# One row-logits pass of a graph kernel: a stored 0/1 mask, PSUM copied by ScalarE, 75 partitions, four rows per transfer

**Trace summary.** How to read it: one execution, slowest core, us unless ns; L and a number is a source line. 1 busy time by engine, 2 the same in 40 slices (tenths; PEclk the granted TensorE clock), 3 DMA queues, 4 the chain that set the end, 5 groups by cost and what they waited for, 6 DMA issues and landing times. The chain is left out here.

```text
span 5266.9 us, 121026 instructions
## 1 busy us (share of the span) xinstructions
PE 3324.1 (63%) x44777; PEld 2779.8 (53%) x44778; DVE 3567.6 (68%) x7913; ACT 1232.2 (23%) x1847; POOL 2169.3 (41%) x2082
## 2 busy tenths in 40 slices
PE   0554444333499746699766997769963666019991
PEld 0343333322399722599625996249963555018881
DVE  3479998873655359755497554975543999458885
ACT  0111111112266410366303663026630000000000
POOL 0677777761111110411204111131114777777772
PEclk9765555557799879799897998879985555559995
DMA  3458888880377529677496774977753777444441
GB/s 67 103 155 258 258 253 279 260 258 13 126 282 283 183 74 263 219 283 282 165 269 223 277 281 164 254 221 276 283 179 91 220 223 216 137 127 126 123 117 46
DMA packets 475102, 1042.52 MB, mean 198 GB/s; under 512 B 79929, under 2 KB 261647, under 8 KB 443800
## 3 DMA queue, kind: packets, MB, share of 16 engines
q1 hardware_dynamic: 390488, 885.19, 51.9%
q0 software_dynamic: 66368, 119.17, 9.1%
q10 hardware_dynamic: 17856, 32.51, 1.6%
HBM read 816.33 MB, written 225.20 MB: 198 GB/s over the span
## 5 line engine op out<-in xcount | busy, mean ns | idle before, releaser
L731 POOL DMA_INDIRECT rows<-table,idx_now x1568 | 1575.4, 1005 | 520.6 <-issue 454.1
L1378 DVE TENSOR_TENSOR me<-hi_hot,e 128x2000 bf16<-128x2000 bf16 x720 | 820.9, 1197 | 631.8 <-DMA hi_hot<-m_d 520.4
L1406 ACT COPY mix<-ps 128x500 f32<-128x500 f32 x960 | 950.9, 1154 | 711.8 <-PE ps L1438 710.3
L1438 PEld LDWEIGHTS ps<-me,lo_hot 128*128 128x128 bf16 x28800 | 776.6, 96 | 81.4 <-DVE me L1378 47.4
L1438 PE MATMUL ps<-me,lo_hot 128*128 128x50 bf16 x28800 | 783.1, 186 | 52.0 <-DVE me L1378 44.1
L1454 PE MATMUL ps<-mix,y 128*128 128x240 f32 x3000 | 646.0, 370 | 3.8 <-issue 3.8
L1454 PEld LDWEIGHTS ps<-mix,y 128*128 128x128 f32 x3000 | 557.4, 190 | 38.2 <-issue 4.8
L1501 POOL DMA_INDIRECT agg<-by_item,to_node x120 | 159.4, 1328 | 909.4 <-ACT by_item L1395 872.1
L1061 DVE TENSOR_SCALAR lo_hot<-iota_l,lo_s 128x128 bf16<-128x128 bf16 x2400 | 411.3, 286 | 0.0
L1207 PE MATMUL ps<-ident,rows 128*128 128x128 f32 x784 | 201.5, 408 | 325.2 <-DMA rows<-table,idx_now 324.9
L1849 DVE SCALAR_TENSOR_TENSOR prod<-hi_b,hi_p,ps 96x784 bf16<-96x784 bf16 x384 | 391.7, 1020 | 6.8 <-DMA hi_b<-hi_d 4.6
(11 more groups left out here) (406 smaller groups left out, 4670.1 us busy)
## 6 DMA issues: line engine op xcount, KB each, us to landing
lo_hot<-l_d SPq DMA_DIRECT2D x240, 1280.0 KB
hi_hot<-m_d SPq DMA_DIRECT2D x240, 500.0 KB
l_d<-lo_hot SPq DMA_DIRECT2D x120, 640.0 KB
lo_b<-lo_d SPq DMA_DIRECT2D x192, 392.0 KB, 6.2
hi_b<-hi_d SPq DMA_DIRECT2D x192, 294.0 KB, 5.1
scan_d<-back SPq DMA_DIRECT2D x196, 256.0 KB, 3.7
ahead<-rows ACTq DMA_DIRECT2D x124, 256.0 KB
early<-ahead SPq DMA_DIRECT2D x124, 256.0 KB
```

Source lines behind the costliest of these rows:

```text
L731: nc.gpsimd.indirect_dma_start(out=self.rows[:, t, :], out_offset=None, in_=table, in_offset=bass.IndirectOffsetOnAxis(ap=self.idx_now[:, ...
L1378: last = v.tensor_tensor(me[:, s, n], hi_hot[:, s], self.e3[:, n, ch * CI:(ch + 1) * CI].rearrange("p (n t) -> p n t", t=2).unsqueeze(2).t ...
L1406: nc.scalar.copy(mix[:, g % 2, :, :, b * BI:(b + 1) * BI].rearrange("p h r i -> p i h r"), ps[:, at:at + BI * HIREL].rearrange("p (i h r) ...
L1438: last = nc.tensor.matmul(ps[:, at:at + HIREL], lo_hot[:, s, item, :], me[:, s, part, item // 2, :, item % 2], start=part == 0, stop=part ...
```

**Timings so far.**

- median of 3 executions: 5270.24 us (5266.15 to 5280.96)
- profiled execution, its own time: 5268.7 us, span 5266.9 us
- VectorE busy, whole span: 3567.6 us (68%)
- TensorE busy, whole span: 3324.1 us (63%)
- ScalarE busy, whole span: 1232.2 us (23%)
- transfers, whole span: 1042.52 MB, mean 198 GB/s
- product of the rounds, VectorE, line 1849: 384 times, 391.7 us, 1020 ns each
- both TensorE multiplications of the rounds: lines 1874 and 1864, 768 instructions each
- a ScalarE copy from PSUM, 128x512 f32, line 1190: 585 ns
- VectorE multiplication, bf16, 128x2000, line 1378: 1197 ns

**Computes.**

```python
for l in range(L):                        # L = 3 rounds
    z, z_i = h @ W1[l], h @ W2[l]
    z_src, z_dst, t = z[src], z[dst], d @ W0[l]
    e = leaky_relu(concatenate([z_src, z_dst, t], axis=1) @ Wa[l])[:, 0]
    ...                                   # segment softmax of e over dst -> alpha
    h = relu(z_i + segment_sum(z_src * alpha[:, None], dst))
```

**Modification.** The high parts are compared once, ahead of the rounds, in the block that gathers the last rows of the first layer: eight broadcasts bring the high parts to four groups of 32 partitions, VectorE compares them with the partition's number, and eight transfers store 25 rows of 0/1 values to the new tensor `mask_d`. In each round the mask rows are loaded in place of the high parts, by three transfers of 25 partitions each, one per bf16 part. A transfer holds four rows of edges in place of two. ScalarE copies the picks from PSUM to bf16 in SBUF, and VectorE multiplies two bf16 operands in SBUF. The 96 partitions (three groups of 32, seven of them unused) become 75. Picks, copies and products have three buffers, and TensorE sums a row two rows behind.

```diff
 ROWS = 3
+RL = 4
+SEG = EP // 4
+PICKS = 3
...
+        self.mask_d = self.dram("mask_d", [NT, EP], BF16)
...
-                    self.split(link, uv[:, :, 0], [self.u96[:, n, 0:NT] for n in range(PARTS)], rest[:])
+                    self.split(link, uv[:, :, 0], [self.u75[:, n, :] for n in range(PARTS)], rest[:])
...
-        lo_b, hi_b = sb("lo_b", [P, ROWS, 2, J], BF16), sb("hi_b", [PARTS * HP, ROWS, 2, J], BF16)
-        lo_hot, prod = sb("lo_hot", [P, 2, J], BF16), sb("prod", [PARTS * HP, 2, 2, HALF], BF16)
+        PH = PARTS * NT
+        lo_b, hi_mask = sb("lo_b", [P, ROWS, RL, J], BF16), sb("hi_mask", [PH, ROWS, RL, J], BF16)
+        lo_hot, picked = sb("lo_hot", [P, PICKS, J], BF16), sb("picked", [PH, PICKS, J], BF16)
+        prod = sb("prod", [PH, PICKS, J], BF16)
         v_end, v_b, v_next = sb("v_end", [P, J]), sb("v_b", [P, J]), sb("v_next", [P, 1])
...
-        PH = PARTS * HP
-        stationary = self.u96[:].rearrange("p k h -> p (k h)")
-        picks = lambda p: ps[0:PH, (p % 2) * 2 * BANK:(p % 2 + 1) * 2 * BANK].rearrange("p (h c) -> p h c", h=2)[:, :, 0:HALF]
+        stationary = self.u75[:].rearrange("p k h -> p (k h)")
+        pick_bank = lambda p: (0, 2, 6)[p % PICKS]
+        picks = lambda p: ps[0:PH, pick_bank(p) * BANK:(pick_bank(p) + 2) * BANK].rearrange("p (h c) -> p h c", h=2)[:, :, 0:HALF]
         total = ps[:, 4 * BANK:6 * BANK].rearrange("p (h c) -> p h c", h=2)[:, :, 0:HALF]
-        row = lambda t, p, n: t.rearrange("(a n) -> a n", a=1)[:, p * J:(p + 2) * J].to_broadcast([n, 2 * J])
+        halves = lambda t: t.rearrange("p (h c) -> p h c", h=2)
         with nc.Block() as block:
             @block.sync
             def _(sp):
-                for q in range(P // 2):
-                    s = q % ROWS
+                for q in range(P // RL):
+                    s, c = q % ROWS, slice(RL * q * J, RL * (q + 1) * J)
                     if q >= ROWS:
-                        sp.wait_ge(self.hot_built.sem, hot0 + 2 * (q - ROWS + 1))
-                    sp.dma_start(lo_b[:, s].rearrange("p r j -> p (r j)"), row(self.lo_d, 2 * q, P)).then_inc(self.row_lo[s].sem, 16)
+                        sp.wait_ge(self.hot_built.sem, hot0 + RL * (q - ROWS + 1))
+                    sp.dma_start(lo_b[:, s].rearrange("p r j -> p (r j)"), self.lo_d.rearrange("(a n) -> a n", a=1)[:, c].to_broadcast(
+                        [P, RL * J])).then_inc(self.row_lo[s].sem, 16)
                     if q >= ROWS:
-                        sp.wait_ge(self.pick_read.sem, read0 + 2 * (q - ROWS + 1))
-                    sp.dma_start(hi_b[:, s].rearrange("p r j -> p (r j)"), row(self.hi_d, 2 * q, PH)).then_inc(self.row_hi[s].sem, 16)
+                        sp.wait_ge(self.pick_read.sem, read0 + RL * (q - ROWS + 1))
+                    for n in range(PARTS):
+                        sp.dma_start(hi_mask[n * NT:(n + 1) * NT, s].rearrange("p r j -> p (r j)"), self.mask_d[:, c]).then_inc(
+                            self.row_hi[s].sem, 16)
...
                 def hot(p):
-                    s = p // 2 % ROWS
-                    dve.wait_ge(self.row_lo[s].sem, lo0[s] + 16 * (p // 2 // ROWS + 1))
-                    if p >= 2:
-                        dve.wait_ge(self.picked.sem, picked0 + p - 1)
-                    v.tensor_scalar(lo_hot[:, p % 2, :], lo_b[:, s, p % 2, :], self.iota_p[:, 0:1], None, ALU.is_equal).then_inc(
+                    s = p // RL % ROWS
+                    dve.wait_ge(self.row_lo[s].sem, lo0[s] + 16 * (p // RL // ROWS + 1))
+                    if p >= PICKS:
+                        dve.wait_ge(self.picked.sem, picked0 + p - PICKS + 1)
+                    v.tensor_scalar(lo_hot[:, p % PICKS, :], lo_b[:, s, p % RL, :], self.iota_p[:, 0:1], None, ALU.is_equal).then_inc(
                         self.hot_built.sem, 1)
 
-                hot(0)
+                for p in range(PICKS):
+                    hot(p)
                 for p in range(P):
-                    if p + 1 < P:
-                        hot(p + 1)
-                    s = p // 2 % ROWS
-                    dve.wait_ge(self.row_hi[s].sem, hi0[s] + 16 * (p // 2 // ROWS + 1))
-                    dve.wait_ge(self.picked.sem, picked0 + p + 1)
-                    if p >= 2:
-                        dve.wait_ge(self.totalled.sem, total0 + p - 1)
-                    v.scalar_tensor_tensor(out=prod[:, p % 2], in0=hi_b[:, s, p % 2, :].rearrange("p (h c) -> p h c", h=2),
-                                           scalar=self.hi_p[0:PH, 0:1], in1=picks(p), op0=ALU.is_equal, op1=ALU.mult).then_inc(
+                    s = p // RL % ROWS
+                    dve.wait_ge(self.row_hi[s].sem, hi0[s] + 16 * PARTS * (p // RL // ROWS + 1))
+                    dve.wait_ge(self.pick_out.sem, out0 + p + 1)
+                    if p >= PICKS:
+                        dve.wait_ge(self.totalled.sem, total0 + p - PICKS + 1)
+                    v.tensor_tensor(prod[:, p % PICKS, :], hi_mask[:, s, p % RL, :], picked[:, p % PICKS, :], ALU.mult).then_inc(
                         self.pick_read.sem, 1)
+                    if p + PICKS < P:
+                        hot(p + PICKS)
...
+            @block.scalar
+            def _(sc):
+                for p in range(P):
+                    sc.wait_ge(self.picked.sem, picked0 + p + 1)
+                    if p >= PICKS:
+                        sc.wait_ge(self.pick_read.sem, read0 + p - PICKS + 1)
+                    nc.scalar.copy(halves(picked[:, p % PICKS, :]), picks(p)).then_inc(self.pick_out.sem, 1)
+
             @block.tensor
             def _(pe):
                 def add(p):
                     pe.wait_ge(self.pick_read.sem, read0 + p + 1)
                     for h in range(2):
                         last = nc.tensor.matmul(ps[:, (4 + h) * BANK:(4 + h) * BANK + HALF], self.row_sel[0:PH, P - 1 - p:2 * P - 1 - p],
-                                                prod[:, p % 2, h, :], start=p == 0, stop=p == P - 1, skip_group_check=True)
+                                                prod[:, p % PICKS, h * HALF:(h + 1) * HALF], start=p == 0, stop=p == P - 1,
+                                                skip_group_check=True)
                     last.then_inc(self.totalled.sem, 1)
 
                 for p in range(P):
                     pe.wait_ge(self.hot_built.sem, hot0 + p + 1)
-                    if p >= 2:
-                        pe.wait_ge(self.pick_read.sem, read0 + p - 1)
+                    if p >= PICKS:
+                        pe.wait_ge(self.pick_out.sem, out0 + p - PICKS + 1)
                     for h in range(2):
-                        at = ((p % 2) * 2 + h) * BANK
-                        last = nc.tensor.matmul(ps[0:PH, at:at + HALF], stationary, lo_hot[:, p % 2, h * HALF:(h + 1) * HALF],
+                        at = (pick_bank(p) + h) * BANK
+                        last = nc.tensor.matmul(ps[0:PH, at:at + HALF], stationary, lo_hot[:, p % PICKS, h * HALF:(h + 1) * HALF],
                                                 start=True, stop=True)
                     last.then_inc(self.picked.sem, 1)
-                    if p:
-                        add(p - 1)
+                    if p >= 2:
+                        add(p - 2)
+                add(P - 2)
                 add(P - 1)
         for n in range(ROWS):
-            rows = len(range(n, P // 2, ROWS))
-            self.row_lo[n].up(16 * rows)
-            self.row_hi[n].up(16 * rows)
+            loads = len(range(n, P // RL, ROWS))
+            self.row_lo[n].up(16 * loads)
+            self.row_hi[n].up(16 * PARTS * loads)
...
                 agg = self.sb("agg", [P, NT, D])
+                hi_seg, hi32 = self.sb("hi_seg", [P, SEG], BF16), self.sb("hi32", [P, 1])
                 cleared = self.dve_done.at + 1
                 with nc.Block() as block:
+                    @block.sync
+                    def _(sp):
+                        part = SEG // 2
+                        cols = lambda s, n: slice(s * SEG + n * part, s * SEG + (n + 1) * part)
+                        for n in range(2):
+                            for s in range(4):
+                                sp.dma_start(hi_seg[s * HP:(s + 1) * HP, n * part:(n + 1) * part],
+                                             self.hi_d.rearrange("(a n) -> a n", a=1)[:, cols(s, n)].to_broadcast([HP, part])).then_inc(
+                                    self.hi_in[n].sem, 16)
+                        for n in range(2):
+                            sp.wait_ge(self.mask_made.sem, n + 1)
+                            for s in range(4):
+                                sp.dma_start(self.mask_d[:, cols(s, n)], hi_seg[s * HP:s * HP + NT, n * part:(n + 1) * part]).then_inc(
+                                    self.loaded.sem, 16)
+                        self.loaded.up(16 * 8)
+                        sp.wait_ge(self.loaded.sem, self.loaded.at)
+
                     @block.vector
                     def _(dve):
```

(54 more changed lines are left out.)

**Effect.** The kernel now needs 3.8% more time.

The changed kernel takes 5475.72 us (median, 5468.41 to 5487.05) against 5275.6 us for the kernel before: ratio 1.0383, 95% interval 1.0368 to 1.0399. It is 200 us slower.

The account below looks back on a forecast made before the run. The prediction took transfers to bound the pass, with mask loads of 25 partitions on five DMA engines. +135 us over the rounds and some 30 us for making the mask gave a sum of 5435 us; it predicted 5430, range 5310 to 5600.

Parts of the forecast that it names:

- The reading of the end of the kernel: Stores at the kernel's end: 53 rows lay on one engine, rows are dealt only evenly, so 25 rows lie on five.
- VectorE's limit would fall and the transfers decide: In the pass: multiplication about 0.47 us, ScalarE's copy about 0.9, so some 1.0 us a row would do; transfers then decide.
- The length of the pass before: Pass of the kernel before: VectorE needs 1.02 + 0.41 = 1.44 us a row, 184 us a round.
- The passes after it: Passes of the changed kernel: 1.77 us a row, 227 us and 3 us of longer start, +45 us a round.
- The two rates: On the five engines in the pass: low parts at 16.6 GB/s per engine, mask rows at 23 GB/s.
- Making the mask: Ahead of the rounds: stores 44 us, loads about 20, the gather beside them hides some 35; adds some 30 us.
- The rival: In the pass: 25 rows spread over all 16 engines, 1.20 us a row, 30 us less a round, 5195 us; faster 0.15.

**Why the prediction was right in direction and size, and which of its terms missed.**

**Main cause.** The changed kernel is 200 us slower (5475.7 against 5275.6 us), because each mask load goes to 25 partitions and so uses five of the 16 DMA engines. Those five carry 8 + 15 = 23 rows of 6272 B for every four rows of edges, the others 8. With each mask load split into 15 and 10 partitions, and the same bytes, the kernel took 5344.4 us, 131 us less; the kernel before, with its loads of 96 partitions made into three of 25 (and 2.0 us a round to clear the unused partitions), took 5414.3 us, 137 us more. The DMA busy share in the changed kernel falls to 3 tenths each time the mask is loaded, and never below, and 5/16 is 0.31.

**The reading of the end of the kernel held.** The prediction took from two stores there, the second of 53 partitions at 16 to 21 GB/s, that those 53 had gone to one engine, and that rows are dealt out only evenly. The Trainium skill ("DMA: Bandwidth & Descriptors", in the section on why a DMA increments its semaphore by 16 and not by 1) states the rule: the engines used are the largest number up to 16 that divides the slowest dimension of both sides. The runs agree with it: the busy share is 0.3 while the mask goes to 25 partitions, and in the middle of the pass it is 0.88 with 15 and 10 (203 rows for four rows of edges, with 14 on the fullest of 16 engines, would be 0.91) and 1.02 with 32.

**That VectorE's limit would fall and the transfers decide held.** With the mask loaded for only the first twelve rows of a pass, the pass took 112 us, 0.88 us a row of edges, in its middle at full TensorE clock and with ScalarE's copies back to back. The product took 0.56 us where 0.47 was estimated, the copy 0.81 where 0.9 was. The fall of the granted clock from 0.97 to 0.53 in the changed kernel comes with the waits: with the waits gone it is 1.00.

**The length of the pass before was mis-sized.** The prediction added VectorE's two medians, 1.44 us a row or 184 us a pass. The passes in fact took 171, 168 and 178 us, as the recorded times of neighbouring instructions overlap (start and length in us, kernel before):

```profile
2020.94 0.41 DVE L1837 TENSOR_SCALAR lo_hot<-lo_b,iota_p 128x784 bf16<-128x784 bf16 x1
...
2021.27 1.02 DVE L1849 SCALAR_TENSOR_TENSOR prod<-hi_b,hi_p,ps 96x784 bf16<-96x784 bf16 x1
```

That hid 34 us of the loss, most of the 47 us by which the forecast rise of 165 us (135 in the passes, 30 for the mask) fell short of the 212 us between the two profiled executions. A count would have shown it: 76 and 75 VectorE instructions in windows of 50 us, two for each row, are 1.32 us a row. The passes after it were forecast well, at 227 us and 3 us of longer start: they took 234, 223 and 222 us, and 4.2 us more to start.

**The two rates came out as used, by luck.** The prediction gave low parts 16.6 GB/s per engine and mask rows 23 GB/s, 3.0 and 4.1 us for four rows of edges, and no reason why mask rows should be the faster ones. In the changed kernel the slices with three tenths of the engines busy move 80 to 123 GB/s, 108 on average or 21.6 for each of five, and those with nine tenths 226 to 273, 261 on average or 16 to 18 for each engine. But the kind of row does not set the rate: with a mask of 32 rows all 16 engines were busy at 239 GB/s, 14.9 each. Nor do larger rows: with four rows per transfer in the kernel before, 16 full engines moved 15.6 GB/s each. The fast rate fits the mask rows here, as five engines load most of them while the others idle. Five engines alone are not the whole reason either: with low parts alone all 16 did 22.1 GB/s each (22.24 MB in 62.9% of 16 x 100 us), and over 23 in single bursts. In the cases at 14.9 to 16.4 GB/s two kinds of loads, low parts with high parts or with mask rows, keep all 16 engines full; what in that slows them stays open.

**Making the mask** was forecast at 30 us and took 35.0. The stores were put at 44 us and took 53.7, from 1208.6 to the first use of `agg` at 1262.3; the loads ahead of them took 18.6 us where 20 was forecast, the compare between them 3.5, and the work beside them, 40.1 us by itself, hid more than the 35 that was taken.

**The rival** was that 25 rows spread over all engines and the kernel gets to 5195 us. They do not, and even the spread forced by hand did not make it faster than before (1.0124 with 15 and 10, 1.0065 with 32 rows). Its sum, 318 KB at 265 GB/s, supposed that saved bytes lighten every engine. With loads of 15 and 10 partitions the fullest engine carries 14 rows of 6272 B for four rows of edges, and before the change it carried 28 of 3136 B, the same 88 KB. The compute engines alone would now take 0.88 us a row of edges in place of 1.35, but the fullest DMA engines had as much to carry as before. The 5195 us do not follow from the terms given either: three rounds 30 us shorter and 30 us for the mask make 5210.

**What is left after the split** is 67 us by the medians (5344.4 against 5277.4), and 85 us between the two profiled executions (spans of 5352.1 and 5266.9). The traces tell 81 of these: 35 us are the making of the mask, 6.5 the later starts, and 39.5 the longer passes, with about 11 of these for larger transfers (the kernel before with four rows per transfer: 528.4 us in place of 517.7). The rest of the 39.5, and why full engines fall from 16.4 to about 15 GB/s each when mask rows are among their rows, stays open.

**What to carry to other kernels.**

Count rows per DMA engine, not bytes: look for the largest number up to 16 that divides the partition count of a transfer, and give a count such as 25 as 15 and 10, or pad it to 32. Here 10% more bytes over 16 engines took 165 us less than fewer bytes over five. When two limits stand side by side (VectorE 97%, DMA 1.0), cutting one alone gains little: 0.47 us less of compute time for each row of edges was worth something only once the mask loads after the twelfth row were left out (5134.1 us against 5276.8). A mean DMA share of 0.6 may be five engines that are full. The share by slices shows it: it stays at or above 3 tenths and keeps coming back there. And the length of a loop is read from its starts or its counts, not from a sum of medians, which here gave 1.44 us in place of 1.32 to 1.40.

**What the runs showed that I had not expected.**

- 16 engines kept full gave 14.9 to 16.4 GB/s each (239 to 263 GB/s in all), whether rows were broadcasts of 3136 or 6272 B or mask rows; with about two thirds or less of them busy on average, an engine gave 18.3 (changed kernel, 17.03 MB in 58.2% of 16 x 100 us) to 22.1 GB/s (low parts alone). A rate taken from a stage with gaps was not that of a full one here.
- A GpSimd gather instruction beside the compare of 12,544 bf16 values on VectorE took 3.58 us in place of 1.00, about as long as the compare (3.54 us).
- With the mask's stores split into 15 and 10 partitions too, the fullest engine carries 16 rows of them in place of 40. That gained 11 us where 15 to 25 were expected, and the median moved by no more than its noise (5341.4 us against 5344.4). The 16 stores held SyncE's queue for 36 us, the eight for 18.
